# Spreading the router weights over the partitions and multiplying with the turned h, in place of turning 16 weighted copies of h

## What was changed

The 16 weighted copies and their 16 transposes go. Instead the router weights of a tile are written as f16 high and low parts (`rw16`, 32 columns, scaled by 256), turned by one f16 product, and copied to SBUF (`rwT`). For each expert one f16 product with a weight matrix that has ones in that expert's two rows (`pick`, broadcast over 128 columns) puts its weights on all 128 partitions of `psS`. VectorE multiplies a bank with the turned h (`hT`, now kept twice), which the logits have already, into `xs` in SBUF (`make_shares`). The f16 high part is then copied by ScalarE from `xs`, and the low part is the difference of two SBUF operands. `make_shares` and `keep_low_shares` stand together behind the norms in VectorE's step, TensorE's wait on `xsT_lo` at the start of a step becomes one on `pd_s` (all four banks multiplied), and GpSimd's copy of `hn` goes. Semaphore declarations and the renaming of `hT` in layer 0 are left out here.

```diff
...
@@ -277,6 +277,10 @@
         prT = sb("prT", [P, P])
         aoT = sb("aoT", [P, 2, P], F16)
         rwz = sb("rwz", [P, 2, E1])
+        rw16 = sb("rw16", [P, 2, E1], F16)
+        rwT = sb("rwT", [2 * E1, P], F16)
+        ident16 = sb("ident16", [P, P], F16)
+        pick = sb("pick", [2 * E1, E1], F16)
         turned_o = sc
         z = part(1, E1, DM)
         zsum = sb("zsum", [P, DM])
...
@@ -690,16 +697,13 @@
                     after(pool, x2_s, 2 * n + 9)
                     pool.sem_inc(taken, 1)
                     pool.tensor_tensor(xt, xt, moen[:, :], ALU.add).then_inc(x2_s, 1)
+                if k is not None or 0 <= off + 6 < T:
+                    fetch(k, off + 6)
                 if k is not None or 0 <= off < T:
                     after(pool, squares_s, n + 1)
                     after(pool, lg_s, T + n)
                     pool.tensor_tensor(norm[:, :], squares[:, :], powr[:, 0:1], ALU.pow).then_inc(norm_s, 1)
-                    after(pool, h_norm, T + n + 1)
-                    pool.sem_inc(taken, 1)
-                    pool.tensor_copy(tile(hres, k, off), hn[:, :]).then_inc(h_kept, 1)
-                if k is not None or 0 <= off + 6 < T:
-                    fetch(k, off + 6)
             def combine(k, off):
...
@@ -748,6 +752,8 @@
             dve.tensor_reduce(kmask[:, :], headmask4[:, :].rearrange("p (j h) -> p j h", j=2), AX.X, ALU.add).then_inc(prep, 1)
             dve.tensor_copy(ident_bf[:, :], ident[:, :]).then_inc(prep, 1)
             dve.tensor_copy(ones_bf[:, :], ones[:, :]).then_inc(prep, 1)
+            dve.tensor_copy(ident16[:, :], ident[:, :])
+            dve.tensor_tensor(pick[:, :], ident[0:2 * E1, 0:E1], ident[0:2 * E1, E1:2 * E1], ALU.add)
             dve.memset(vx[:, :, :, :, :, :, :], 0.0).then_inc(prep, 1)
             dve.wait_ge(prep, 6)
             for h in range(2):
...
@@ -1080,20 +1086,19 @@
                         add_bias(k, t - 1)
                 add_bias(k, BLOCKS - 1)
-            def weigh(k, off):
-
-                i = number(k, off)
-                after(dve, xsT_p, i * 4)
-                after(dve, h_kept, T + i + 1)
-                dve.tensor_tensor(xs[:, :, :], tile(hres, k, off).unsqueeze(1).broadcast_to([P, E1, DM]),
-                                  tile(rw, k, off).unsqueeze(2).broadcast_to([P, E1, DM]), ALU.mult).then_inc(xs_s, 1)
+            def make_shares(i, buffer, c):
+
+                after(dve, xsT_p, i * 4 + c + 1)
+                if c == 0:
+                    after(dve, hT_s, T + i + 1)
+                dve.tensor_tensor(xs[:, 4 * c:4 * c + 4, :], psS[:, c, :].rearrange("p (e t) -> p e t", e=4),
+                                  hT[:, buffer, :].unsqueeze(1).broadcast_to([P, 4, P]), ALU.mult).then_inc(pd_s, 1)
             def keep_low_shares(i, buffer, c):
                 after(dve, xsT_s, i * 4 + c + 1)
-                dve.scalar_tensor_tensor(xsT[:, buffer, 1, 4 * c:4 * c + 4, :].rearrange("p e t -> p (e t)"), psS[:, c, :], SHARE,
-                                         xsT[:, buffer, 0, 4 * c:4 * c + 4, :].rearrange("p e t -> p (e t)"),
-                                         ALU.mult, ALU.subtract).then_inc(xsT_lo, 1)
+                dve.tensor_tensor(xsT[:, buffer, 1, 4 * c:4 * c + 4, :], xs[:, 4 * c:4 * c + 4, :],
+                                  xsT[:, buffer, 0, 4 * c:4 * c + 4, :], ALU.subtract).then_inc(xsT_lo, 1)
             def step(k, off):
                 n = number(k, off)
...
@@ -1105,13 +1110,11 @@
                 if has(1):
                     maxima(T + n + 1)
                 dve.drain()
+                if has(3):
+
+                    after(dve, x2_s, 2 * n + 8)
                 if has(1):
                     shift_scores(T + n + 1, (off + 1) % 2)
-                if has(3):
-
-                    after(dve, x2_s, 2 * n + 8)
-                if has(1 - E_LAG):
-                    weigh(k, off - E_LAG + 1)
                 dve.drain()
                 if has(3):
                     dve.bn_stats(stats[:, 1, :], tile(xres, k, off + 3))
...
@@ -1185,12 +1188,18 @@
                     dve.tensor_scalar(moen[:, :], moe2[:, :], mv[:, 0, 0:1], root[:, 0:1], ALU.subtract, ALU.mult).then_inc(moe_n, 1)
                 if has(0):
                     after(dve, hT_p, T + n)
-                    after(dve, h_kept, T + n)
                     dve.tensor_scalar(hn[:, :], x3, mv[:, 2, 0:1], root[:, 2:3], ALU.subtract, ALU.mult).then_inc(h_norm, 1)
                 if has(3):
                     after(dve, xc_ps, T + n + 3)
                     dve.tensor_scalar(xn[:, :], tile(xres, k, off + 3), mv[:, 1, 0:1], root[:, 1:2],
                                       ALU.subtract, ALU.mult).then_inc(x_norm, 1)
+                if has(1 - E_LAG):
+                    for c in range(4):
+                        make_shares(m + 1, (off + 1 - E_LAG) % 2, c)
+                dve.drain()
+                if has(1 - E_LAG):
+                    for c in range(4):
+                        keep_low_shares(m + 1, (off + 1 - E_LAG) % 2, c)
                 dve.drain()
                 if has(-1):
                     dve.reciprocal(grec[:, :], gsum[:, :])
...
@@ -1200,19 +1209,18 @@
                 dve.drain()
                 if has(-1):
                     dve.tensor_scalar(tile(rw, k, off - 1), gpr[:, :], grec[:, 0:1], None, ALU.mult)
-                if has(1 - E_LAG):
-                    for c in range(2):
-                        keep_low_shares(m + 1, (off + 1 - E_LAG) % 2, c)
-                if has(1 - E_LAG):
-                    for c in range(2, 4):
-                        keep_low_shares(m + 1, (off + 1 - E_LAG) % 2, c)
+                    after(dve, rwT_p, n - 1)
+                    dve.tensor_scalar(rw16[:, 0, :], gpr[:, :], grec[:, 0:1], SHARE, ALU.mult, ALU.mult)
                 if has(5):
                     j = (off + 1) % 2
                     gt = tile(gate, k, off + 5)
                     dve.wait_ge(fetched_s[j], (n + 5 - j) * 16 + 32)
                     dve.scalar_tensor_tensor(moe[:, :], fetched[:, j, 0, :], gt[:, 0:1], tile(hres, k, off + 5), ALU.mult, ALU.add)
-                    dve.drain()
+                dve.drain()
+                if has(-1):
+                    dve.scalar_tensor_tensor(rw16[:, 1, :], tile(rw, k, off - 1), SHARE, rw16[:, 0, :],
+                                             ALU.mult, ALU.subtract).then_inc(rw16_s, 1)
                 if has(-1 - E_LAG):
                     after(dve, ao_s, m)
...
@@ -1324,11 +1332,10 @@
                     m.then_inc(hid_sb, 1)
             def evacuate_shares(i, buffer, c):
-                after(act, xsT_p, i * 4 + c + 1)
+                after(act, pd_s, i * 4 + c + 1)
                 after(act, qkv_p, i - 1)
-                act.activation(xsT[:, buffer, 0, 4 * c:4 * c + 4, :].rearrange("p e t -> p (e t)"), psS[:, c, :], ACT.Copy,
-                               scale=SHARE).then_inc(xsT_s, 1)
+                act.copy(xsT[:, buffer, 0, 4 * c:4 * c + 4, :], xs[:, 4 * c:4 * c + 4, :]).then_inc(xsT_s, 1)
             def weight_outputs(k, off, c):
...
@@ -1373,7 +1380,13 @@
                     w.then_inc(qx_w, 2)
                 if has(-1):
                     after(act, lg_p, T + n - 1)
-                    act.copy(hT[:, :], psT[:, 3 * P:4 * P]).then_inc(hT_s, 1)
+                    after(act, pd_s, 4 * n - 8)
+                    act.copy(hT[:, (off - 1) % 2, :], psT[:, 3 * P:4 * P]).then_inc(hT_s, 1)
+                if has(1 - E_LAG):
+
+                    after(act, rwT_p, m + 2)
+                    after(act, xsT_p, 4 * m + 4)
+                    act.copy(rwT[:, :], psT[0:2 * E1, 2 * P:3 * P]).then_inc(rwT_s, 1)
                 if has(0):
                     evacuate_probs(T + n, 1)
                 if has(1):
...
@@ -1594,7 +1607,8 @@
                 after(pe, z_s, upto(4 * (i - 3) + c + 1, 4 * T) if isinstance(i, int) else 4 * (i - 3) + c + 1)
                 for e in range(4 * c, 4 * c + 4):
-                    w = pe.transpose(psS[:, c, (e % 4) * P:(e % 4 + 1) * P], xs[:, e, :], ident[:, :])
+                    w = pe.matmul(psS[:, c, (e % 4) * P:(e % 4 + 1) * P], pick[:, e:e + 1].broadcast_to([2 * E1, P]), rwT[:, :],
+                                  start=True, stop=True)
                 w.then_inc(xsT_p, 1)
             def project(i, buffer, c):
...
@@ -1619,7 +1633,7 @@
                     return k is not None or 0 <= off + lag < T
-                after(pe, xsT_lo, upto(4 * m + 4, 4 * T))
+                after(pe, pd_s, upto(4 * m + 4, 4 * T))
                 if has(1):
                     after(pe, qx_w, 2 * T + 2 * n + 4)
                     after(pe, kT_w, T + n + 2)
...
@@ -1641,6 +1655,10 @@
                     pe.transpose(psT[:, 0:P], ctok[:, off % 2, :], ident[:, :])
                     after(pe, x_norm, T + n + 3)
                     pe.transpose(psT[:, P:2 * P], xn[:, :], ident[:, :]).then_inc(xc_ps, 1)
+                if has(1 - E_LAG):
```

(21 more changed lines are left out.)

## The program it belongs to

```python
rw = _gating(hidden_states, sim_matrix, gates).reshape(b, t, E)      # E = 16
q = jnp.einsum('btc,ech,bte->bth', hidden_states, q_proj, rw)
k = jnp.einsum('btc,ech,bte->bth', hidden_states, k_proj, rw)
v = jnp.einsum('btc,ech,bte->bth', hidden_states, v_proj, rw)
...
ao = jnp.einsum('bqk,bkh->bqh', attn, v)
out = jnp.einsum('bth,ehc,bte->btc', ao, o_proj, rw)
```

## Where the time went without the edit

| what | before |
|---|---|
| time, median of 3 | 2029.06 us |
| the profiled execution's own time | 2026.96 us |
| its span | 2024.9 us |
| TensorE (PE) busy | 1695.2 us, 84% |
| VectorE (DVE) busy | 1411.5 us, 70% |
| ScalarE (ACT) busy | 1165.3 us, 58% |
| GpSimd (POOL) busy | 1006.8 us, 50% |
| granted TensorE clock, mean | 0.926 |
| the same in the loop, 1200 to 1400 us | 1.00 |
| chain that ended last | PE 55%, DVE 19%, issue 8%, DVE queue 7% |

### One profiled run, no edit

The page is one execution under the profiler, slowest core; times in us unless marked ns, Lnnn a source line. Parts: engine busy times, 40 slices in busy tenths (PEclk is TensorE's granted clock), DMA queues, the critical chain, the costliest instruction groups (busy, mean ns, idle before and its releaser), DMA issues.

```text
span 2024.9 us, 53194 instructions
## 1 busy us (share of the span) xinstructions
PE 1695.2 (84%) x15277; PEld 1306.1 (65%) x15277; DVE 1411.5 (70%) x4591; ACT 1165.3 (58%) x3374; POOL 1006.8 (50%) x1504
## 2 busy tenths in 40 slices
PE   3976999980028986689999999999999999999996
PEld 2875888870017885567666667666676676666663
DVE  2786888867881112777887777877787777877762
ACT  2766888860003332356666666666666666666664
POOL 3222333330004444426766667666676667666454
PEclk9997999995559998599999999999999999999998
DMA  5000000000005463101111011101111011100000
GB/s 183 14 20 12 25 22 25 22 23 11 23 5 82 79 80 54 33 15 22 23 23 20 19 23 23 23 17 22 23 23 23 16 23 23 23 19 20 12 5 7
DMA packets 91187, 58.81 MB, mean 29 GB/s; under 512 B 16768, under 2 KB 82688, under 8 KB 91136
## 3 DMA queue, kind: packets, MB, share of 16 engines
q1 hardware_dynamic: 84480, 44.57, 7.6%
q0 software_dynamic: 6656, 13.64, 6.4%
HBM read 44.28 MB, written 13.89 MB: 29 GB/s over the span
## 4 chain that ended last, share of the span: by engine, by line
PE 55%; DVE 19%; issue 8%; DVEq 7%; ACT 4%; DMA 3%; POOL 2%; SPq 1%; POOLq 0%; ACTq 0%
PE psP L1607 14%; PE psO L1449 11%; PE psR L1441 7%; PE psS L1433 4%; DVE xsT L1094 3%; PE psS L1569 3%; DVEq L1215 2%; PE psS L1681 2%; ACT pT L1238 2%; PE psS L1629 2%; DVE arena L936 2%; PE psR L1579 2%; PE psO L1579 2%; DMA rows_in<-h_rows,token 2%; ACT arena L1341 1%
## 5 line engine op out<-in xcount | busy, mean ns | idle before, releaser
L1607 PE MATMUL psP<-w,xsT 128*128 128x384 f16 x3072 | 541.1, 326 | 2.3 <-ACT qkv L1355 2.3
L1607 PEld LDWEIGHTS psP<-w,xsT 128*128 128x128 f16 x3072 | 299.7, 98 | 185.5 <-issue 2.6
L712 POOL TENSOR_TENSOR arena<-arena 128x512 f32<-128x512 f32 x192 | 341.7, 1780 | 36.1 <-POOL arena L712 20.8
L1341 ACT ACTIVATE arena<-psS,rwz 128x128 f32<-128x128 f32 x1024 | 278.8, 401 | 85.2 <-PE psS L1681 79.5
L1238 ACT COPY pT<-psR 128x512 f32<-128x512 f32 x256 | 151.8, 593 | 160.7 <-PE psR L1441 160.4
L1449 PE MATMUL psO<-vx,pT 128*64 128x18 f32 x4096 | 241.4, 215 | 1.5 <-ACT pT L1238 1.5
L1449 PEld LDWEIGHTS psO<-vx,pT 128*64 128x64 f32 x4096 | 228.7, 141 | 5.4 <-issue 1.5
L659 POOL DMA_INDIRECT rows_in<-h_rows,token x80 | 75.7, 946 | 238.7 <-DVE token L1053 144.2
L776 DVE TENSOR_REDUCE mx<-psS 128x16 f32<-128x1024 f32 x128 | 156.7, 1224 | 52.6 <-PE psS L1433 45.4
L1441 PE MATMUL psR<-ident,es 128*128 128x128 f32 x1024 | 170.5, 291 | 14.7 <-ACT pT L1238 13.4
L1681 PE MATMUL psS<-wo,aoT 128*128 128x512 f16 x768 | 179.1, 384 | 0.9 <-DVE aoT L1219 0.9
(11 more groups left out here) (300 smaller groups left out, 3264.2 us busy)
## 6 DMA issues: line engine op xcount, KB each, us to landing
ctok<-in_ctx_dram SPq DMA_DIRECT2D x128, 64.0 KB, 1.8
vdup<-in_ctx_dram SPq DMA_DIRECT2D x128, 64.0 KB, 2.8
expert_rows<-rows_out SPq DMA_DIRECT2D x40, 128.0 KB, 2.0
h_rows<-hres SPq DMA_DIRECT2D x32, 128.0 KB, 1.8
arena<-in_L_ffn_W_dram SPq DMA_DIRECT2D x16, 256.0 KB, 4.2
out_dram<-result SPq DMA_DIRECT2D x64, 64.0 KB, 2.6
fetched<-expert_rows,fetch_row POOLq DMA_INDIRECT x128, 3.5
rows_in<-h_rows,token POOLq DMA_INDIRECT x80, 4.1
```

The source lines that it names most:

```text
L712: pool.tensor_tensor(z[:, 0:4, :], z[:, 0:4, :], z[:, 4 * c:4 * c + 4, :], ALU.add).then_inc(z_half, 1)
L1341: w = act.activation(z[:, e, :], psS[:, c, (e % 4) * DM:(e % 4 + 1) * DM], ACT.Copy, scale=rwz[:, off % 2, e:e + 1])
L1607: w = pe.matmul(psP[:, 0:3 * DM], xsT[:, buffer, x_part, e, :], w16[:, w_part, e, :], start=(e == 0 and part == 0), stop=(e == E1 - 1 and ...
```

## Forecast, written ahead of the run

VectorE's tail and TensorE's work were taken to bound the loop: a step grows 2.4 us, 18.2 to 20.6, over 60 to 64 steps 145 to 150 us, less a little in the ramps: about 2170 us, range 2110 to 2210.

## On the chip

Change in run time: +17.0%.

The changed kernel takes 2374.26 us (median of 4 runs, 2374.04 to 2374.61) against 2028.86 us before (4 runs): 345 us more, a ratio of 1.1697 with a 95% interval of 1.1676 to 1.1717. From here "after" is the changed kernel.

The account below looks back on a forecast made before the run.

Parts of the forecast that it names:

- The ring: Loop: VectorE's tail, then TensorE's work to the value products, wait on each other in turn; a step grows 2.4 us.
- It ends some 3.0 us later: VectorE's tail: aoT's low part, behind the added operations, ends 3.0 us later, near 1422.9 instead of 1419.96 us.
- Only then comes the aoT low part: VectorE's tail: aoT follows four multiplications, four low subtractions and two router operations; TensorE stands about 2.3 us a step.
- The savings: What the change removes pays little: f16 products save TensorE 0.5 to 1 us, but where VectorE sets the pace.
- the weighing: VectorE's removed work in mid-step, 2.43 us, just ahead of its idle time for the value products; its removal pays little.
- The other side: If aoT's wait had more room, only earlier bank release counts, 1 us a step off, near 1970 us; faster 0.08.

## Review

### Why the prediction was wrong

The forecast was 2170 us, in a range of 2110 to 2210, slower; measured were 2374.26 us. The direction and its reason were right, the size was less than half.

**The main cause.** VectorE ends its step with results that TensorE waits for: the low part of the attention output (aoT) and the router weights for the next turning. The change put four multiplications of a bank (2.47 us) and kept four low shares (2.50 us) in front of them, so that aoT came 13.3 and 15.0 us after TensorE's value products (attention probabilities by values) instead of 9.75, and TensorE stood idle 3.5 and 5.4 us in turns. What shows that it is this order: with the changed kernel's work kept whole, and only its order changed (the router weights and aoT ahead of most low shares, the squares and the expert outputs' sum, moe, behind them, and ScalarE's copy of q and k ahead of the exponentials), the kernel took 2061 us, so 313 of 345 us went. And the kernel before with nothing but five VectorE operations added ahead of aoT took 2520 us; they delayed aoT by 6.5 us, so that run shows what a delay brings and not the size of this one.

**The ring.** The forecast was that VectorE's tail and TensorE's work close a ring, and that it grows by 2.4 us a step, 145 to 150 us in all; 2.4 us over 60 to 64 steps are in fact 144 to 154 us. That part held: with GpSimd's additions cut to 8 of 128 columns and TensorE kept busy in its idle time, so without the two costs that follow, the kernel took 2187 us, 158 us over before, 2.5 us a step.

**The step that failed: "It ends some 3.0 us later".** It was 4.4 us, in the mean of the two kinds of step. I had priced the operations behind the low shares as in the kernel before, where they run ahead of GpSimd's additions of the output. Moved 3 us back, they stand beside them: moe took 1.46 us in one step of two instead of 0.33, the 16-column router operation 1.1 to 1.2 us instead of about 0.2. Cutting the additions to 8 of 128 columns brought the 14.2 us from the value products to aoT down to 12.7, 2.9 us over before, so the 3.0 us were right but for these collisions of VectorE with GpSimd, 1.5 us a step. The reading of a bank of scores in PSUM (1.23 us) kept its length beside the same additions. The Trainium skill (SBUF — State Buffer, "Who interferes with whom") says that a VectorE instruction with two SBUF inputs contends with a GpSimd instruction that reads SBUF, and that the order of issue decides which of them waits. The trace agrees that they contend: the 1.46 us ended 0.15 us behind the addition of 1.25 us beside it. Which was issued first it does not show, as VectorE's start is recorded 0.06 us ahead of GpSimd's. The trace of the kernel before has its warning too. Its weighing, with both inputs in SBUF, ran from 1423.35 to 1425.78 us, and the addition beside it took 3.11 us, the one ahead of it 1.27:

```profile
1422.36 1.27 POOL L712 TENSOR_TENSOR arena<-arena 128x512 f32<-128x512 f32 x1 [0.18 <-POOL arena L712]
...
1423.80 3.11 POOL L712 TENSOR_TENSOR arena<-arena 128x512 f32<-128x512 f32 x1 [0.17 <-POOL arena L712]
```

**The step that was missing: TensorE behind the stall.** The forecast let TensorE go on at its old pace after the wait. But behind 5.4 us of idle time it worked 3.5 us at a granted clock of 0.50, which is 1.2 of 2.4 GHz, and the stretch from aoT to the end of the value products took 9.7 us. Before, it took 8.4, of which 0.8 were still the scores, so this is 2.1 us more work. With GpSimd's additions cut down and the idle time filled the stretch took 8.0 us at a clock of 1.00: 1.7 of the 2.1 us were the clock, the other 0.4 the turning of the router weights and the hand-over, for which the forecast had 0.1. Filling the idle time alone, with 28 useless transposes, brought the clock in the loop from 0.89 to 0.99 and the time down by 79 us. The Trainium skill (TensorE: Matmul & The Clock Gate, "What's actually happening") says that the clock follows how busy TensorE has been, slow being the default that work releases. The trace agrees, with 0.50 behind idle time and 1.00 once work had gone on.

Collisions and clock together cost 187 us: with both taken away the kernel took 2187 us in place of 2374. The whole step adds up: aoT 4.4 us later, less the 0.8 us that the scores used to cover, and 2.1 us more work behind it are the 5.7 us by which a step grew.

**"Only then comes the aoT low part".** I named one hand-over and gave the router weights 0.1 us of turning and no wait. With aoT alone moved forward the kernel still took 2276 us or more, TensorE standing 4.2 us for the router weights. With the low shares moved to the very end of VectorE's step it took 2458 us, as the next tile's maxima and then ScalarE came late and the low shares themselves collided with the additions (250 us less with these cut down). For the size of the loss that made no difference, since the two hand-overs lie side by side in the changed kernel; for a repair it did.

**The savings.** That the f16 products save TensorE 0.5 to 1 us where VectorE sets the pace was right: eight take 0.61 us where eight transposes took 1.04, some 0.85 us a step with two groups of eight, with no gain in time. That the weighing, 2.43 us, pays nothing was right too: VectorE now stands 3.09 us for the q k product where it had been.

**The other side.** The case for 1970 us was that only the earlier release of the banks counts. The scores did start 0.6 to 0.9 us earlier behind the value products, and TensorE then stood for aoT all the same. The gain needed slack behind aoT, and the trace had shown only 0.73 us of it.

### What to carry to other kernels

In a software-pipelined loop with in-order engines, list every result that another engine takes from an engine's step, with its slack, before anything is put in front of it; moving a block of work past one hand-over only shows the next one. Price a moved operation beside what it will then run next to, not where it ran before. And a stall of TensorE can cost more than its length: behind those of 3.5 and 5.4 us here it worked for a while at half clock.

### What the runs showed of the hardware that was not expected

An added load made the kernel faster: 28 unused transposes in an idle stretch, 3.28 us of TensorE a step, took 79 us off.

The clock can fall late. After 3.51 us idle the turning still ran at full pace (0.66 us), and only the projections behind it were slow (3.68 us for twelve, 0.63 mean clock in 1431.1 to 1435.7 us). In the kernel with small additions the work behind an idle time of 2.56 us began at half clock (1.11 us for the same turning).

A VectorE operation of 16 columns can take almost seven times its length: 1.24 us beside an addition of GpSimd, 0.18 us in the kernel with the additions cut down and the idle time filled. The maxima, which read their large operand from PSUM, were spared. Timeline of the kernel with all hand-overs early, where the maxima of the scores stand wholly beside an addition:

```profile
1402.45 1.26 POOL L716 TENSOR_TENSOR arena<-arena 128x512 f32<-128x512 f32 x1 [0.18 <-POOL arena L716]
...
1402.52 1.23 DVE L782 TENSOR_REDUCE mx<-psS 128x16 f32<-128x1024 f32 x1
```
